# Value products of a 16-head attention: probabilities moving in f32 through four 32-column tiles of TensorE, in place of split half-precision products

## The edit

The values are kept in f32, each head's 8 columns in a 32-column block that is zero elsewhere, and become the weights of a 32-column tile; the probabilities move, unsplit. Four heads (one of each g) go to the four column tiles; the four blocks i add up in the same place, so that bankU holds attn already transposed. A second set of products with blocks of ones (one_sb) gives the denominators, each repeated over the 8 rows of its head, so that the reciprocal is taken of 128x128 numbers in place of 128x16. The splits, the transpose and its eviction, and the loop's fillers are dropped; row maxima are taken 1024 columns at a time, and the order of the steps around the loop's end is changed with them.

```diff
-        v_sb = sb("v_sb", [128, NB, NH, VC], F16)
+        v_sb = sb("v_sb", [128, NB, NG, NG, SLOT])
+        one_sb = sb("one_sb", [128, NG, SLOT])
...
-            pool.memset(v_sb[:, :, :, DH:DH + 1], 1.0).then_inc(v_init, 1)
-            pool.memset(v_sb[:, :, :, VC - 1:VC], 0.0).then_inc(v_init, 1)
+            for c in range(NC):
+                pool.memset(v_sb[:, c * CB:(c + 1) * CB], 0.0).then_inc(v_init, 1)
+                if c == 0:
+                    pool.memset(one_sb[:], 0.0).then_inc(one_init, 1)
+                    pool.wait_ge(one_init, 1)
+                    for i in range(NG):
+                        pool.memset(one_sb[:, i, DH * i:DH * i + DH], 1.0).then_inc(one_init, 1)
...
-            for b in range(NB):
-                if b < NB - 1:
-                    lo_part(b, 0)
-                lo_part(b, 1)
-                if b in (1, 3, 5):
-                    add_gbias(b // 2 + 1)
+            for c in range(1, NC):
+                add_gbias(c)
...
-                dve.tensor_reduce(mcol[:, b % 2, SLOT * i:SLOT * i + NG], bankA[i % 2][:].rearrange("p (g s) -> p g s", g=NG),
+                dve.tensor_reduce(mcol[:, b % 2, 2 * SLOT * n:2 * SLOT * (n + 1)].rearrange("p (i w) -> p i w", i=2)[:, :, 0:NG],
+                                  bankA2[:].rearrange("p (i g s) -> p i g s", i=2, g=NG),
                                   axis=AX.X, op=ALU.max, negate=True).then_inc(max_done, 1)
...
-                dve.reciprocal(rden[:], sums(b)[:, :, DH]).then_inc(rden_done, 1)
+                dve.reciprocal(rden[:], bankU[:, T:2 * T]).then_inc(rden_done, 1)
...
-                dve.tensor_tensor(attn[:, b % 2, :].rearrange("p (h d) -> p h d", h=NH), sums(b)[:, :, 0:DH],
-                                  rden[:].unsqueeze(2).to_broadcast([128, NH, DH]), ALU.mult).then_inc(attn_done, 1)
+                dve.tensor_tensor(attnT[:, b % 2, :], bankU[:, 0:T], rden[:], ALU.mult).then_inc(attn_done, 1)
...
             for i in range(NB):
+                if i >= 3:
+                    invert(i - 3)
+                    normalise(i - 3)
                 rowmax(i, 0)
-                rowmax(i, 1)
...
                 if i >= 3:
-                    invert(i - 3)
-                if i >= 4:
-                    residual(i - 4)
-                if i >= 3:
-                    normalise(i - 3)
-                rowmax(i, 2)
-                rowmax(i, 3)
...
+                    residual(i - 3)
+                rowmax(i, 1)
...
+                    stats_x2(i - 3)
+                    aggr_x2(i - 3)
...
                 for i in (2 * n, 2 * n + 1):
-                    for g in range(NG):
-                        h = 4 * g + i
-                        u = bankU[:, h * UC:(h + 1) * UC]
-                        s = slice((4 * i + g) * T, (4 * i + g + 1) * T)
-                        v_hi_1, v_lo = v_sb[:, b, h, 0:UC], v_sb[:, b, h, UC:UC + DH]
-                        pe.matmul(u, hi_of(prob[:, b % 2, s]), v_hi_1, start=True, stop=False)
-                        pe.matmul(u[:, 0:DH], hi_of(prob[:, b % 2, s]), v_lo, start=False, stop=False, skip_group_check=True)
-                        ins = pe.matmul(u, prob_lo[:, b % 2, s], v_hi_1, start=False, stop=True)
+                    for at, weights in ((0, None), (T, one_sb[:, i, :])):
+                        for g in range(NG):
+                            s = slice((4 * i + g) * T, (4 * i + g + 1) * T)
+                            ins = pe.matmul(bankU[SLOT * g:SLOT * g + SLOT, at:at + T],
+                                            v_sb[:, b, g, i, :] if weights is None else weights, prob[:, b % 2, s],
+                                            start=(i == 0 and at == 0), stop=(i == NG - 1), skip_group_check=True)
                 ins.then_inc(pv_mm, 1)
...
             for i in range(2, NB):
                 scores_and_shifted(i, 0, i - 2)
                 max_T(i - 1)
+                times_v(i - 2, 0)
                 if i >= 3:
-                    fill_U(2)
-                    times_v(i - 3, 1)
-                if i >= 4:
-                    times_wo(i - 4)
+                    times_wo(i - 3)
                 scores_and_shifted(i, 1, i - 1)
-                times_v(i - 2, 0)
-                fill_U(3)
-                if i >= 3:
-                    attn_T(i - 3)
+                times_v(i - 2, 1)
```

More of the change, by code:

```diff
@@ L42 @@
 SCALE = float(DH) ** -0.5
-VC = 2 * (DH + 1)
-UC = DH + 1
 ROW = 2 * D + 8
@@ L126, in program @@
         xnT = prob[:, 0, 2 * CT:4 * CT].rearrange("p (n t) -> p n t", n=2)
-        prob_lo = sb("prob_lo", [128, 2, NH * T], F16)
-        rden = sb("rden", [128, NH])
-        attn = sb("attn", [128, 2, D])
+        rden = sb("rden", [128, T])
         attnT = sb("attnT", [128, 2, T])
@@ L181, in program @@
         outb = over_q(OBUF, D)
-        bankA = [ps(f"bankA{n}", [128, 512]) for n in range(2)]
+        bankA2 = ps("bankA", [128, 2 * 512])
+        bankA = [bankA2[:, 512 * n:512 * n + 512] for n in range(2)]
         bankC = ps("bankC", [128, 4 * 512])
@@ L193, in program @@
         attn_zero = sem("attn_zero")
-        mcol_zero, v_init, fill_done, ids_done = (sem(n) for n in ("mcol_zero", "v_init", "fill_done", "ids_done"))
+        mcol_zero, v_init, one_init, fill_done, ids_done = (sem(n) for n in ("mcol_zero", "v_init", "one_init", "fill_done", "ids_done"))
         eps_set, bn1, agg1, std1, rst1, nmr1, xn_dve, xn_pool = (
@@ L197, in program @@
         xnT_mm, xnT_ev, q_mm, k_mm, v_mm = (sem(n) for n in ("xnT_mm", "xnT_ev", "q_mm", "k_mm", "v_mm"))
-        q_hi, q_lo, k_hi, k_lo, v_hi, v_lo = (
-            sem(n) for n in ("q_hi", "q_lo", "k_hi", "k_lo", "v_hi", "v_lo"))
+        q_hi, q_lo, k_hi, k_lo, v_ev = (
+            sem(n) for n in ("q_hi", "q_lo", "k_hi", "k_lo", "v_ev"))
         q_ready = [sem(f"q_ready{c}") for c in range(NC)]
@@ L205, in program @@
         s1_mm, max_done, mT_mm, mT_ev = (sem(n) for n in ("s1_mm", "max_done", "mT_mm", "mT_ev"))
[L206 to L209, removed]
+        s2_mm, exp_done, pv_mm = (sem(n) for n in ("s2_mm", "exp_done", "pv_mm"))
+        rden_done, attn_done, wo_mm, x2_done = (
+            sem(n) for n in ("rden_done", "attn_done", "wo_mm", "x2_done"))
         bn2, agg2, std2_done, rst2, nmr2_done, xn2_act, xn2_dve = (
@@ L228, in qbank @@
             return bankC_[0] if c < NC - 1 else bankC_[2]
-        LAST_LO = 2 * NB - 2
         NORM2_ROUND = 13
-        def lo_count(b, n):
-            return 2 * b + n + 1 - (2 * b + n > LAST_LO)
         LAST = NB - CB
@@ L244, in of_dve, with v_place @@
             return 0 if b < LAST else (b - LAST + 1) // 2
-        def hi_of(p):
-            return p.bitcast(BF16).rearrange("p (n two) -> p n two", two=2)[:, :, 1]
+        def v_place(c):
+            flat = v_sb[:, c * CB:(c + 1) * CB].rearrange("p b g i w -> p (b g) (i w)")
+            return bass.AP(flat.tensor, flat.offset, [flat.ap[0], [NG * SLOT, CB * NG], [SLOT + DH, NG], [1, DH]])
         block = ctx.enter_context(nc.Block())
@@ L470, in v_hi_part @@
                 act.wait_ge(v_mm, c + 1)
-                act.activation(v_sb[:, c * CB:(c + 1) * CB, :, 0:DH],
-                               vbank.rearrange("p (b h d) -> p b h d", b=CB, h=NH), ACT.Copy).then_inc(v_hi, 1)
+                act.wait_ge(v_init, c + 1)
+                act.activation(v_place(c), vbank.rearrange("p (n i d) -> p n i d", i=NG, d=DH), ACT.Copy).then_inc(v_ev, 1)
             def q_hi_part(c):
@@ L487, in _ @@
             std_x(2)
-            act.wait_ge(v_init, 2)
             v_hi_part(0)
@@ L512, in exps @@
                     act.wait_ge(pv_mm, 2 * (b - 2) + half + 1)
-                    act.wait_ge(lo_pool, lo_count(b - 2, half))
                 s = slice(half * 1024, half * 1024 + 1024)
@@ L521, in ev_mT @@
                 act.activation(mT[:, b % 2, :], bankX[:, 0:T // 2].bitcast(F16), ACT.Copy).then_inc(mT_ev, 1)
[L523 to L527, removed]
             def std_x2(c0, c1):
@@ L559, in _ @@
                     q_hi_part(3)
-                if i >= 3:
-                    ev_attnT(i - 3)
                 if i == NORM2_ROUND:
@@ L569, in _ @@
             ev_x2T(0)
-            ev_attnT(NB - 2)
             ev_x2T(1)
             norm2(1, range(2 * CB, 3 * CB))
-            ev_attnT(NB - 1)
             ev_x2T(2)
@@ L613, in scale1 @@
                 dve.scalar_tensor_tensor(nmr[:, s], mv[:, s, 0], -1.0, rstd[:, s], ALU.mult, ALU.mult).then_inc(nmr1, 1)
-            dve.memset(attn[:].bitcast(U32), 0).then_inc(attn_zero, 1)
+            dve.memset(attnT[:].bitcast(U32), 0).then_inc(attn_zero, 1)
             dve.memset(eps_col[:], EPS).then_inc(eps_set, 1)
@@ L630, in k_lo_part @@
                                          ALU.add, ALU.subtract).then_inc(k_lo, 1)
[L632 to L638, removed]
             def q_lo_part(c):
@@ L659, in _, with rowmax @@
             stats_x(3)
-            v_lo_part(0)
             k_lo_part(1)
             scale1(3)
```

(135 more changed lines are left out.)

## What the kernel has to compute

```python
wq = (q @ wq_w.T + wq_b).reshape(b, t, H, DH)      # q = layernorm(x); k = v = ctx
wk = (k @ wk_w.T + wk_b).reshape(b, t, H, DH)
wv = (v @ wv_w.T + wv_b).reshape(b, t, H, DH)
scores = jnp.einsum('bthd,bshd->bhts', wq, wk) / jnp.sqrt(jnp.float32(DH))
probs = jax.nn.softmax(scores, axis=-1)
attn = jnp.einsum('bhts,bshd->bthd', probs, wv)
x = x + jnp.tanh(g_xattn[0]) * (attn.reshape(b, t, d) @ wo_w.T + wo_b)
...
# layernorm(x), gate, argmax over 8 experts, y = relu(xf @ w1.T + b1) @ w2.T + b2
x = x + jnp.tanh(g_ffn[0]) * y_of_the_chosen_expert
```

## Where the time went without the edit

| | before |
|---|---|
| time, median of 3 | 204.25 us |
| profiled execution | 204.25 us, span 202.5 us, mean granted clock 0.846 |
| TensorE busy (matmul) | 165.4 us, 82% |
| VectorE busy | 107.8 us, 53% |
| ScalarE busy | 84.2 us, 42% |
| GpSimd busy | 116.8 us, 58% |
| chain that ended last | PE 48%, POOL 19%, DVE 9%, issue 8% |

### One profiled run, no edit

One profiled execution on the slowest core, in us unless ns is written; L12 is line 12 of the kernel. 1 busy time (PEld: TensorE's weight loads), 2 busy tenths in 40 slices (PEclk: granted clock), 3 DMA queues, 4 the chain that ended last, 5 costly groups with the idle time before them and its releaser, 6 DMA issues.

```text
span 202.5 us, 6220 instructions
## 1 busy us (share of the span) xinstructions
PE 165.4 (82%) x2294; PEld 125.6 (62%) x2294; DVE 107.8 (53%) x324; ACT 84.2 (42%) x173; POOL 116.8 (58%) x113
## 2 busy tenths in 40 slices
PE   7766956899999899997799993637986988999960
PEld 2244624576767677775577872513456988989950
DVE  1685656656668899988724582216001434435530
ACT  0443457444445565668767440100021444444410
POOL 5054023587788999994876047373410567567770
PEclk9997979755579999999856999555897999999995
DMA  5865353799400000000000002227475755848310
GB/s 158 288 240 177 132 180 105 243 322 389 124 3 3 3 0 8 5 3 3 0 3 3 0 30 107 80 80 268 149 237 178 271 201 185 302 147 302 126 40 15
DMA packets 18031, 25.87 MB, mean 128 GB/s; under 512 B 2366, under 2 KB 11456, under 8 KB 18000
## 3 DMA queue, kind: packets, MB, share of 16 engines
q1 hardware_dynamic: 16016, 21.70, 32.0%
q0 software_dynamic: 1408, 3.22, 4.6%
q10 hardware_dynamic: 576, 0.54, 0.8%
HBM read 10.23 MB, written 4.69 MB: 74 GB/s over the span
## 4 chain that ended last, share of the span: by engine, by line
PE 48%; POOL 19%; DVE 9%; issue 8%; another core or an unknown queue 6%; ACT 3%; DMA 3%; SPq 1%; POOLq 0%; ACTq 0%; DVEq 0%
POOL prob_lo L389 13%; PE bankA L875 7%; PE bankC L1188 6%; PE bankU L1007 4%; POOL out L426 4%; PE bankX L1199 3%; PE bankU L1199 3%; PE bankA L935 3%; PE bankC L914 2%; DMA x_sb<-in_x 2%; DVE mcol L672 2%; PE bankC L904 2%; PE bankX L1048 2%; PE bankU L1023 2%
## 5 line engine op out<-in xcount | busy, mean ns | idle before, releaser
L389 POOL TENSOR_TENSOR prob_lo<-prob 128x1024 f16<-128x1024 f32 x31 | 58.3, 1896 | 18.5 <-ACT prob L515 16.0
L672 DVE TENSOR_REDUCE mcol<-bankA 128x4 f16<-128x512 f32 x64 | 41.1, 684 | 8.7 <-PE bankA L935 8.7
L515 ACT ACTIVATE prob<-bankC 128x1024 f32<-128x1024 f32 x32 | 32.4, 1020 | 11.6 <-PE bankC L945 11.6
L410 POOL DMA_INDIRECT sorted_rows<-token_row,slot x16 | 15.8, 985 | 17.8 <-DVE slot L759 13.8
L846 DVE TENSOR_SCALAR qk_st<-bankC,qk_st 128x128 f32<-128x128 f32 x40 | 12.2, 347 | 25.0 <-PE bankC L1188 25.0
L1023 PEld LDWEIGHTS bankU<-v_sb,prob 128*128 128x128 bf16 x256 | 21.1, 100 | 6.0 <-DVE attn L696 3.1
L1023 PE MATMUL bankU<-v_sb,prob 128*128 128x9 f16 x256 | 23.1, 169 | 1.6 <-POOL prob_lo L389 0.9
L426 POOL DMA_INDIRECT out<-qk_st x20 | 19.8, 990 | 6.4 <-issue 6.4
L585 ACT ACTIVATE qk_st<-bankA 128x128 f32<-128x128 f32 x20 | 5.4, 277 | 42.4 <-PE bankA L1176 38.2
L1024 PE MATMUL bankU<-v_sb,prob 128*128 128x8 f16 x256 | 22.7, 168 | 0.0
L1025 PE MATMUL bankU<-v_sb,prob_lo 128*128 128x9 f16 x256 | 22.6, 167 | 0.0
(11 more groups left out here) (118 smaller groups left out, 313.7 us busy)
## 6 DMA issues: line engine op xcount, KB each, us to landing
qk_st<-experts SPq DMA_DIRECT2D x20, 322.0 KB
qk_st<-sorted_rows SPq DMA_DIRECT2D x20, 132.0 KB, 2.6
experts<-in_wexp SPq DMA_DIRECT2D x8, 258.0 KB, 5.2
qk_st<-k_part SPq DMA_DIRECT2D x16, 128.0 KB, 2.1
qk_st<-q_part SPq DMA_DIRECT2D x16, 128.0 KB, 2.1
experts<-in_wexp SPq DMA_DIRECT2D x8, 256.0 KB, 5.2
x_sb<-in_x SPq DMA_DIRECT2D x4, 256.0 KB, 5.9
ctx_sb<-in_ctxT SPq DMA_DIRECT2D x4, 256.0 KB, 6.4
```

The costliest lines, as they stand in the source:

```text
L389: pool.tensor_tensor(prob_lo[:, b % 2, s], prob[:, b % 2, s], hi_of(prob[:, b % 2, s]), ALU.subtract).then_inc(lo_pool, 1)
L515: act.activation(prob[:, b % 2, s], bankC[:, s], ACT.Exp, scale=SCALE).then_inc(exp_done, 1)
L672: dve.tensor_reduce(mcol[:, b % 2, SLOT * i:SLOT * i + NG], bankA[i % 2][:].rearrange("p (g s) -> p g s", g=NG), axis=AX.X, op=ALU.max, ne ...
```

## A guess before measuring

The prediction took a VectorE and TensorE cycle through the single bankU to set the loop's round at 4.7 us, with no gain there. Sum: 204.25 - 7 (behind the loop) + 2 (start), about 199 us, range 186 to 217.

## Timing with the edit

New time over old: 1.0238, so slower.

The change made the kernel slower: 211.34 us (median of 12 runs, 206.60 to 214.58) against 203.91 us before (12 runs, 200.84 to 215.30). The ratio is 1.0238, 95% interval 1.0153 to 1.0323: slower clear of noise, but whether by more than 2% stays open. Times are medians of all executions, except for the ratio and for times called "near the fastest", which take only the executions within 1.5% of the fastest of the same kernel in its set: here 207.23 us against 202.43. On another chip, beside the kernel before again, it was 208.45 us against 203.23 (near the fastest, a single execution of 203.84 against 202.86). The profiled execution took 210.97 us, its span is 208.6 us and the mean granted clock 0.911, higher than before (0.846).

What follows compares the result with a forecast made beforehand.

Steps and rivals of the forecast that it cites:

- The round: Attention loop, one batch: reciprocal, normalising, value products, projection, scores and row maximum with handoffs take 4.7 us.
- new cycle through the single bankU: Attention loop: VectorE's statistics, reciprocal and normalising must end before the next batch's first value products; round 4.7 us.
- As the mean of before: no gain there.: Attention loop: the new round of 4.7 us equals the old mean over twelve rounds, so the loop gains nothing.
- the loop's term in the sum: Attention loop's twelve rounds: no gain or loss entered in the forecast total.
- Four normalisings behind the loop: Behind the loop: without transposes, evictions and splits between them, they should end about 7 us earlier.
- The start: Before the loop: GpSimd clears a far larger v_sb before it normalises x, which may cost 2 us.
- The strongest way to the other side: Loop without fillers: clock stays at half, rounds take 6.4 us, 20 us more, kernel about 219 us; slower overall 0.31.
- Four tiles at once: Loop's value products: 16 f32 products per half, run as four groups of four at once, take about 0.9 us.

Runs made afterwards that it cites:

- the old loop: The kernel before, 203.91 us, and the kernel before with its reciprocal taken of 128x128 numbers in place of 128x16, 209.89 us.

## Review

### Why the prediction was wrong

Main cause: the change needs the reciprocal of 128x128 denominators where 128x16 were enough, and this instruction (0.94 us in place of 0.26) lies in a closed cycle of VectorE and TensorE; a round of the loop (one batch) at full clock rose from 4.01 to 4.75 us, and VectorE's own work in it from 3.67 to 4.22. With the reciprocal of 16 columns alone (the normalisation of the other tokens left out) the round fell to 4.05 us and the kernel took 201.78 us, against 203.98 for the kernel before beside it; the change as it is took 211.34 against 203.91. A second cause, of like size, is one step of VectorE that waits for a square root ahead of batch 14: with it moved back alone the kernel took 204.81 us. Both edits together gave 196.35 us.

Point by point, the forecast being 199 us (range 186 to 217), faster:

- The round. It was put at 4.7 us, by a new cycle through the single bankU. Measured 4.74 to 4.75, and the chain shows that cycle. The terms were off and made up for each other: reciprocal 0.7 forecast and 0.95 measured, products 0.9 and 1.08, the row maximum 1.3 at most and 1.21; the scores lie hidden behind the residual (0.35).
- "As the mean of before: no gain there." Here the first step failed. The 4.7 us of before was a mean over rounds at half the clock (5.9 us) and at full clock (4.01); the new 4.7 was for full clock alone, nothing was added for dips and stalls, and the loop's term in the sum was put at nothing. Like for like the round became 0.74 us longer. The twelve rounds rose from 56.89 to 61.49 us, 4.6 us more, dips on both sides included: before had its three slow rounds, after had one with TensorE standing still 1.9 us for nothing that the profile shows (6.75 us) and one near half the clock (6.91).
- Four normalisings behind the loop, without transposes, evictions and splits, were to end about 7 us earlier. This was the largest miss: from the normalising of batch 12 to that of batch 15 it took 6.0 us more (23.09 against 17.13), 13 us from the forecast. The 7 us were a count of what is dropped; by the forecast's own round of 4.7 us three rounds would take 14.1 us, 3 less than before. VectorE's order was not followed either: the step that waits for ScalarE's square root stands ahead of the reciprocal of batch 14, and TensorE, with nothing to do for 4.3 us, then ran at a mean clock of 0.58. In the kernel before it stood there too, and VectorE waited 2.38 us for it. With that step moved the stretch took 16.76 us; with fillers in the wait, and the step left, 20.24. So the step accounts for 6.3 of the 13 us. In the run with the step moved another 3.2 us pass between the end of batch 15's products and its reciprocal, while VectorE waits for and works through the routing steps that stand ahead; taking those away was not tried.
- The start. GpSimd's longer clearing of v_sb was to cost 2 us; batch 0 was normalised 2.7 us earlier, at 39.50 against 42.19. The scatter is as large: in all traces of the changed kernel and its edits it lies between 36.57 and 40.52, with the old loop at 42.19 and 40.59. No cost shows; that the splits being gone make it earlier is not shown.
- The strongest way to the other side was named as a clock at half for want of fillers, 219 us. It came out on the other side for another reason. The mean clock rose, from 0.846 to 0.911, and with fillers put back into the loop and the end of it the kernel took 206.74 us, its rounds still 4.75. With the step moved and no filler in the loop the clock was 1.00 from 40 to 110 us, and the common round was 4.75 as well.
- Four tiles at once. The sum took it that four 32-column products run side by side. They do: 32 passes took 1.08 us, while the expert products, one after another (each with 128 columns of weights to load), take 21.3 us for 160 passes, 0.133 us each, or 4.3 us for 32. The Trainium skill, "TensorEngine Tiling (Array Packing)", section "Theoretical Speedup", gives up to 4x for a dimension of 32 or less. The trace agrees, with about 4 by this comparison.

Left open: why TensorE stands still for 1.9 us in the middle of a group near 52 us. All traces of the changed kernel and its edits have such a stop, of 1.7 to 2.5 us, in a round of 6.1 to 7.4 us; the kernel before has none in its loop, so about 2 us of the loss belong to it. It was not taken apart.

### What to carry to other kernels

A mean round is not a limit: split it by the granted clock, and compare the new round with the old one at the same clock. Add up each engine's own work in the new round as well: it is a limit that no overlap removes. When a layout changes so that a small result is repeated over partitions, price the instruction that works on it at its new width, and ask whether it stands between the last reader and the next writer of a single buffer; there nearly all of its length comes onto the round. Where work is taken out ahead of an engine that goes in order, read its list again: whatever waits for another engine there was harmless only as long as something else was later.

### What the hardware showed that was not expected

VectorE's reciprocal out of PSUM costs much more for each column than other work: 241 ns for 128x16 (in the run with the short reciprocal) and 938 for 128x128, so about 6.2 ns a column (697 / 112). The multiplication of 128x128 took 292 ns in all, and the row maximum out of PSUM went from 684 ns for 512 columns to 1220 for 1024, about 1.05 ns a column (536 / 512). The Trainium skill, "VectorE: DVE Perf Modes", section "First, the fixed hardware budget", says that the reciprocal runs as an iterated divide with a repeat count of 8; it gives no time, and the trace agrees in that the instruction is several times dearer by the column.
